# A graph network on one core: setup work of ScalarE and the first sums re-timed over the counting stage

### What does this kernel compute?

```python
h = jnp.maximum(_layernorm(x, axis=-1), 0.0)
def step(h, _):
    messages = h[col] @ W_msg.T + b_msg                 # row, col = src, dst
    agg = jax.ops.segment_sum(messages, row, num_segments=3125)
    gi = agg @ W_ih.T + b_ih
    gh = h @ W_hh.T + b_hh
    i_r, i_z, i_n = jnp.split(gi, 3, axis=-1)
    h_r, h_z, h_n = jnp.split(gh, 3, axis=-1)
    r = jax.nn.sigmoid(i_r + h_r)
    z = jax.nn.sigmoid(i_z + h_z)
    n = jnp.tanh(i_n + r * h_n)
    return (1.0 - z) * n + z * h, None
h, _ = jax.lax.scan(step, h, None, length=5)
return x + h
```

### Which lines change?

Seven things are moved; nothing is added to or left out of the computation, and the recurrent steps from the second on are untouched. The ReLU with the norm's scale runs for two chunks of `x` in each half batch from 0 to 9, where it ran for three from 0 to 6; the transposes of `x` begin a half batch later. First messages come every fifth half batch (was every second), with their second part two half batches behind the first, all in bank 6. The sign sums stand at 36, 39, 42 and 44 (were 32, 33, 34, 34), the product of their check at 46 (was 35), the flag behind round 12 (was 9). Early sums begin at half batch 24 (was 28) and may follow their chunk's counts by 9 half batches (was 14); the tiles of banks 6 and 7 come behind six chunks (was bank 7 behind three). The scratch is laid out in another order, and the waits of the transposing DMAs follow it: chunks 4 and 5 lie over `xs`, chunk 6 over the edge windows, chunk 7 over `small`.

```diff
-    H0_BEFORE = {2: (0, 1, 2), 3: (3, 4, 5), 4: (6,)}
+    H0_BEFORE = {2: (0,), 3: (1, 2), 4: (3,), 5: (4,), 6: (5,), 7: (6,)}
...
-    FLAG_AFTER = 9
+    FLAG_AFTER = 12
-    RELU_AT = {b: range(6 + 3 * b, min(9 + 3 * b, NX)) for b in range(7)}
+    RELU_AT = {b: range(6 + 2 * b, min(8 + 2 * b, NX)) for b in range(10)}
-    XT_AT, MSG_AT, SIGNS_AT, NVAL_AT = 4, 13, 32, 35
-    SUMS_FROM, LEAD, QUOTA, BANK7_LATE = 28, 14, 2, 3
+    XT_AT, MSG_AT, MSG_EVERY, MSG_REST, SIGNS_AT, NVAL_AT = 5, 13, 5, 2, 36, 46
+    SUMS_FROM, LEAD, QUOTA, LATE_CHUNKS = 24, 9, 2, 6
...
+        xs = carve(NX * H).rearrange("p (k f) -> p k f", f=H)
+        dst_i = carve(NG * CAP, i32).rearrange("p (g e) -> p g e", g=NG)
+        src_i = carve(NG * CAP, i32).rearrange("p (g e) -> p g e", g=NG)
         small = carve(50)
...
-        xs = carve(NX * H).rearrange("p (k f) -> p k f", f=H)
...
-        init_bank = [(0, 1, 6)[j % 3] for j in range(NT)]
+        init_bank = [6] * NT
...
                 if k == EARLY_AT:
+                    sp.wait_ge(xT_ready, NXT)
+                if k == EARLY_AT + 2:
+                    sp.wait_ge(keyT_ready, NG)
+                if k == EARLY_AT + 3:
                     sp.wait_ge(nval_summed, 1)
-                    sp.wait_ge(xT_ready, NXT)
...
-                if MSG_AT <= b < MSG_AT + 2 * NT and (b - MSG_AT) % 2 == 0:
-                    j = (b - MSG_AT) // 2
+                if MSG_AT <= b < MSG_AT + MSG_EVERY * NT and (b - MSG_AT) % MSG_EVERY == 0:
+                    j = (b - MSG_AT) // MSG_EVERY
                     hi_part(j, j, init_bank[j], featT0)
-                if MSG_AT < b <= MSG_AT + 2 * NT and (b - MSG_AT) % 2 == 1:
-                    lo_of_first((b - MSG_AT) // 2)
+                if MSG_AT <= b < MSG_AT + MSG_EVERY * NT and (b - MSG_AT) % MSG_EVERY == MSG_REST:
+                    lo_of_first((b - MSG_AT) // MSG_EVERY)
                 if b == SIGNS_AT:
                     act.wait_ge(keys_ready, NG)
                     sum_signs(0, cl_f[0:BG])
-                if b == SIGNS_AT + 1:
+                if b == SIGNS_AT + 3:
                     act.wait_ge(signs_summed, 1)
                     sum_signs(1, cl_f[0:BG, :, 0:P])
-                if b == SIGNS_AT + 2:
+                if b == SIGNS_AT + 6:
                     act.wait_ge(signs_summed, 2)
                     sum_signs(2, cl_f[0:BG, 0:NG - 1, P:CAP])
+                if b == SIGNS_AT + 8:
                     act.wait_ge(signs_summed, 3)
                     sum_signs(3, cl_f[0:BG, NG - 1:NG, P:CAP])
...
-                if j >= 3:
-                    pe.wait_ge(msg_lo, j - 2)
+                if j >= 1:
+                    pe.wait_ge(msg_lo, j)
...
-            late = acc0_tile(7)
-            SUMS = [(k, part, j) for k in range(BANK7_LATE) for part in range(2) for j in range(EARLY) if j != late]
-            SUMS += [(k, part, late) for k in range(BANK7_LATE) for part in range(2)]
-            SUMS += [(k, part, j) for k in range(BANK7_LATE, NCH - HELD) for part in range(2) for j in range(EARLY)]
+            late = (acc0_tile(6), acc0_tile(7))
+            SUMS = [(k, part, j) for k in range(LATE_CHUNKS) for part in range(2) for j in range(EARLY) if j not in late]
+            SUMS += [(k, part, j) for k in range(LATE_CHUNKS) for part in range(2) for j in late]
+            SUMS += [(k, part, j) for k in range(LATE_CHUNKS, NCH - HELD) for part in range(2) for j in range(EARLY)]
...
-                if b == SUMS_FROM:
-                    pe.wait_ge(msg_lo, NT)
```

More of the change, by code:

```diff
@@ L143, in gnn_gated_recurrent_kernel @@
         seg_f = carve(NG * SEG).rearrange("p (g e) -> p g e", g=NG)
-        dst_i = carve(NG * CAP, i32).rearrange("p (g e) -> p g e", g=NG)
-        src_i = carve(NG * CAP, i32).rearrange("p (g e) -> p g e", g=NG)
         cl_f = carve(NG * CAP).rearrange("p (g e) -> p g e", g=NG)
@@ L977, in first_rest @@
                                  start=False, stop=True, skip_group_check=True).then_inc(msg_rest, 1)
-            late = acc0_tile(7)
-            SUMS = [(k, part, j) for k in range(BANK7_LATE) for part in range(2) for j in range(EARLY) if j != late]
-            SUMS += [(k, part, late) for k in range(BANK7_LATE) for part in range(2)]
-            SUMS += [(k, part, j) for k in range(BANK7_LATE, NCH - HELD) for part in range(2) for j in range(EARLY)]
+            late = (acc0_tile(6), acc0_tile(7))
+            SUMS = [(k, part, j) for k in range(LATE_CHUNKS) for part in range(2) for j in range(EARLY) if j not in late]
+            SUMS += [(k, part, j) for k in range(LATE_CHUNKS) for part in range(2) for j in late]
+            SUMS += [(k, part, j) for k in range(LATE_CHUNKS, NCH - HELD) for part in range(2) for j in range(EARLY)]
             def early_sum(k, part, j):
-                if (k, part, j) == (0, 0, late):
+                if (k, part, j) == (0, 0, late[0]):
+                    pe.wait_ge(msg_lo, NT)
+                if (k, part, j) == (0, 0, late[1]):
                     pe.wait_ge(flag_ready, 1)
@@ L1004, in _ @@
                     edge_key_transposes(KEYS_AT[b])
[L1005 to L1008, removed]
+                if MSG_AT <= b < MSG_AT + MSG_EVERY * NT and (b - MSG_AT) % MSG_EVERY == 0:
+                    first_messages((b - MSG_AT) // MSG_EVERY)
+                if MSG_AT <= b < MSG_AT + MSG_EVERY * NT and (b - MSG_AT) % MSG_EVERY == MSG_REST:
+                    first_rest((b - MSG_AT) // MSG_EVERY)
                 if b == NVAL_AT:
```

### What does the profiler show before the change?

How to read it: one execution, slowest core, us unless ns; L and a number is a source line. 1 busy time by engine, 2 the same in 40 slices (tenths; PEclk the granted TensorE clock), 3 DMA queues, 4 the chain that set the end, 5 groups by cost and what they waited for, 6 DMA issues and landing times.

```text
span 659.2 us, 8333 instructions
## 1 busy us (share of the span) xinstructions
PE 604.3 (92%) x3378; PEld 314.6 (48%) x3378; DVE 305.4 (46%) x488; ACT 221.8 (34%) x409; POOL 30.0 (5%) x36
## 2 busy tenths in 40 slices
PE   2288898988899999999999999999999999999994
PEld 1165555555554454444454444455444454444452
DVE  5979799999953750222251222233222223022225
ACT  0599666666635430111141111121111112111112
POOL 2482000000000000000000000000000000000000
PEclk9999899999999999999999999999999999999999
DMA  5159777877670211000031000031000014300001
GB/s 132 39 98 203 122 136 145 150 137 136 130 151 1 48 34 20 1 1 0 1 64 36 0 0 0 0 64 36 0 0 0 0 27 73 97 1 16 17 16 54
DMA packets 124157, 36.01 MB, mean 55 GB/s; under 512 B 115707, under 2 KB 122906, under 8 KB 124124
## 3 DMA queue, kind: packets, MB, share of 16 engines
q1 hardware_dynamic: 123404, 33.94, 27.1%
q0 software_dynamic: 720, 1.61, 1.0%
HBM read 5.28 MB, written 1.60 MB: 10 GB/s over the span
## 4 chain that ended last, share of the span: by engine, by line
PE 71%; DVE 20%; ACT 4%; DMA 3%; issue 2%; ACTq 0%; DVEq 0%; SPq 0%
PE ps L1079 40%; DVE adj L599 16%; PE ps L1042 4%; PE ps L1049 4%; PE ps L1043 4%; PE ps L1045 4%; PE ps L1048 4%; PE ps L1046 4%; PE ps L962 3%; PE ps L992 2%; ACT adj L787 1%; PE ps L954 1%; DMA adj<-msgs 1%; DMA adj<-in_dst_dram,adj 1%; ACT msgs L806 1%
## 5 line engine op out<-in xcount | busy, mean ns | idle before, releaser
L1079 PE MATMUL ps<-adj,msgs 126*128 126x504 f16 (+2 forms) x1400 | 270.2, 352 | 0.0
L1079 PEld LDWEIGHTS ps<-adj,msgs 126*128 126x128 f16 (+1 forms) x1400 | 127.0, 98 | 143.9 <-issue 12.8
L641 DVE SCALAR_TENSOR_TENSOR work<-ps,cols,work 128x504 f32<-128x504 f32 (+1 forms) x35 | 23.8, 681 | 286.7 <-ACT work L844 286.5
L599 DVE TENSOR_TENSOR adj<-work,adj 128x3072 f16<-128x3072 f16 (+1 forms) x129 | 138.3, 1140 | 6.4 <-PE ps L954 6.4
L854 ACT ACTIVATE work<-ps,cols 128x504 f32<-128x504 f32 (+1 forms) x28 | 17.7, 632 | 282.0 <-PE ps L1049 250.8
L954 PE MATMUL ps<-adj 128*128 128x150 f16 x972 | 82.4, 224 | 19.4 <-DVE adj L599 14.8
L954 PEld LDWEIGHTS ps<-adj 128*128 128x128 f16 x972 | 65.3, 100 | 63.2 <-DVE adj L599 25.9
L992 PE MATMUL ps<-adj,msgs 126*128 126x504 f16 x288 | 84.3, 380 | 0.0
L806 ACT ACTIVATE msgs<-ps 128x450 f16<-128x450 f32 x132 | 70.9, 543 | 33.2 <-PE ps L954 31.1
L647 DVE TENSOR_TENSOR work<-hT,work 128x504 f32<-128x504 f32 (+1 forms) x35 | 21.8, 624 | 28.7 <-ACT work L848 28.7
L962 PE MATMUL ps<-hT,WmT 128*128 128x504 f32 (+1 forms) x70 | 32.8, 549 | 0.0
(11 more groups left out here) (122 smaller groups left out, 377.0 us busy)
## 6 DMA issues: line engine op xcount, KB each, us to landing
msgs<-in_x_dram SPq DMA_DIRECT2D x1, 1512.0 KB
out_dram<-msgs SPq DMA_DIRECT2D x6, 252.0 KB
msgs<-msgs SPq DMA_TRANSPOSE x28, 3.2
adj<-msgs SPq DMA_TRANSPOSE x19, 5.7
adj<-in_L_gnn_W_ih_dram SPq DMA_DIRECT2D x1, 192.0 KB, 3.2
adj<-in_L_gnn_W_hh_dram SPq DMA_DIRECT2D x1, 192.0 KB, 3.4
adj<-in_dst_dram,adj POOLq DMA_INDIRECT x10, 2.8
msgs<-adj SPq DMA_TRANSPOSE x7, 4.2
```

Of the source, the lines that this page charges most:

```text
L599: ins = nc.vector.tensor_tensor(slot[q][:, at:at + rows * width].rearrange("p (t j d) -> p t j d", t=rows, d=2), key.broadcast_to(shape), ...
L1079: last = nc.tensor.matmul(bank[:, 0:w], msgs[0:ROWS[k], mpart(0, k, part):mpart(0, k, part) + H], adj[0:ROWS[k], k * RS + TW * j:k * RS + ...
```

### How long did it take before?

| what | value |
|---|---|
| time, median of 3 runs | 662.99 us (661.1 to 663.54) |
| profiled execution, its own time | 661.1 us |
| its span | 659.2 us |
| TensorE busy (matmul) | 604.3 us, 92% |
| VectorE busy | 305.4 us, 46% |
| ScalarE busy | 221.8 us, 34% |
| one-hot codes (L599, to `adj`), VectorE | 129 instructions, 138.3 us |
| count matmuls (L954), TensorE | 972 instructions, 82.4 us |
| early sums (L992), TensorE | 288 instructions, 84.3 us |

### What was predicted before the run?

The prediction took VectorE's one-hot codes to bound the counting stage; 0.85 + 3.8 - 1.0 + 1.7 = 5.4 us off 663.0 gave 657.7 us, with a range of 654.5 to 661.8 us.

### Did it help?

The edit saved 0.93% of the run time.

The changed kernel takes 656.59 us (median of 4 runs, 656.03 to 657.62) against 663.26 us for the kernel before on the same chip; the ratio is 0.9907, 95% interval 0.9887 to 0.9927, thus 4.8 to 7.5 us less. The profiled execution took 656.9 us, its span is 655.1 us (before: 661.1 and 659.2).

What follows compares the result with a forecast made beforehand.

Steps and rivals of the forecast that it cites:

- VectorE bounds the stage, its idle time is what can be won: Counting stage, 77.7 to 162 us: VectorE busy for all 84.3 us, so gains come from its earlier idle time and leftover sums.
- The waits for half batches 7 and 11 shrink by 0.85 us only: VectorE's 3.13 and 0.81 us waits for counts behind ScalarE's copies: 0.85 us saved, the first mostly lengthening the second.
- 3.8 us of waits for the flag and the held-up counts go, 1 us comes back: VectorE's waits of 2.54 us for the flag and 1.30 us for counts vanish; 1 us is given back.
- the 1 us: Half batches 36 to 46: guessed loss as messages, signs and denser sums share them and ScalarE is about as loaded as VectorE.
- The reading of the flag's row: VectorE's waits: 2.54 us taken as for the flag, 1.30 us as for counts held up behind the flag's sign sums.
- Eight sums fewer behind the last half batch, 1.7 us: After the last half batch: the shorter lead leaves 16 sums instead of 24, saving 1.7 us.
- TensorE's slack: Counting stage: TensorE has 8.1 us of slack in 84.3, so earlier sums should not hold up VectorE.
- VectorE waits four times: Ahead of the full stretch: VectorE waits 3.13 and 0.81 us for counts, 2.54 for the flag, 1.30 for held-up counts.
- The other side, a lead too short for the transposing DMA: Lead of 9: sums wait for the DMA, half a microsecond in ten chunks, ending about 664 us; no separate chance given.

### Why was the prediction right, and what it had wrong?

The kernel became faster, by 6.7 us of 663.3 (interval of the ratio 0.9887 to 0.9927), where 5.4 us were forecast. The main cause is that the sign sums of ScalarE, with their check's product and flag, no longer hold up the counting stage. With these three alone put back as they were, the kernel took 659.4 us instead of 656.6 (ratio to before 0.9958 instead of 0.9907), and VectorE waited 4.93 us near 70 to 78 us instead of 1.18. That is about half of the gain: 2.8 of 6.7 us by the medians, 0.0051 of 0.0093 by the ratios, and 3.55 of 5.59 us in the traces, counted from VectorE's first one-hot round to the first product of the recurrent steps. The sign sums act on two paths: ScalarE's copies of the counts come late behind them (1.8 and 1.2 us apart before, where VectorE makes a half batch in 0.84 us), and TensorE stands 2.06 us at the check's product, which waits for the last of them. Which path costs how much was not measured, as the product moved with the sums in every run; an estimate from the rows gives the product's wait 0.7 us.

The forecast's terms add to 5.35 us. Those that it named came to 4.90 us in the traces (0.62, 2.66 and 1.62), and 0.78 us came from waits that it had left out; that the total fits so well is in part luck.

- **VectorE bounds the stage, its idle time is what can be won.** Right. From 77.7 to 162 us it is busy for all of the 84.3 us before and after.
- **The waits for half batches 7 and 11 shrink by 0.85 us only**, because ScalarE must do nearly the same work by then. Right in kind: 3.94 us became 3.32, and the round for half batch 11 starts 0.62 us earlier, counted from the first round; ScalarE has no idle time from 33 to 43 us in either trace. The first wait did turn into a longer second one, 0.62 and 2.70 us. The normalisations were never put back alone; with them, sign sums, flag and lead put back together, the kernel took 663.6 us against 663.4 before. So these parts together hold the whole gain within the noise of about 1 us, but the share of the normalisations by itself was not measured.
- **3.8 us of waits for the flag and the held-up counts go, 1 us comes back.** The size was right, 2.66 us net against 2.8, but by luck: the 1 us was a guess, and 1.18 us of waits came. Its reason is borne out in part, since with the first messages back at every second half batch, away from the sign sums, the waits near 73 us fall to 0.21 us. The reading of the flag's row was wrong: the prediction took 2.54 us as the flag's own and 1.30 us as that of the sums. With the sign sums packed again and their product behind them, but the flag left three rounds later, VectorE still waited 0.48 and 2.91 us, for counts. With the flag back too it was 4.93 us in all. So moving the flag without the sign sums renames most of this wait; the other 1.54 us went with TensorE's clock, which fell at the stall in one trace and not in the other, and whether the flag's place brings that about is open.
- **Eight sums fewer behind the last half batch, 1.7 us.** Right: 16 were left where 24 were, the stretch from VectorE's last round to the first recurrent product fell from 13.58 to 11.96 us, and with the old lead put back it was 13.59 us.
- **TensorE's slack (8.1 us in the 84.3 from 77.7 to 162 us) carries the earlier sums without holding up VectorE.** This step failed. It took the slack from a stretch without messages and sign sums. Between 69 and 78 us TensorE also has message products and waits for ScalarE, and there the denser sums cost VectorE 0.7 us (waits of 1.18 us, 0.48 with the old lead). Behind 165 us it went the other way: 0.77 us of waits with the new lead, 1.55 before and 1.15 with only the old lead put back. All in all the shorter lead gains 1.3 us in the traces; the times (656.6 us, and 657.9 with the old lead) agree, but their intervals overlap.
- **VectorE waits four times.** It waited twice more, 1.15 and 0.40 us, behind 165 us. The prediction left these out, and 0.78 us of the gain lies there.
- **The messages' new place has no term of its own.** Spread to every fifth half batch they run into the sign sums, which the prediction had only in its guess of 1 us. With them back at every second one the trace reaches the first recurrent product 0.8 us earlier. This part of the change costs a little, by one trace against one; the time of that single run, 656.1 us, is within the spread of the changed kernel's.
- **The other side, a lead too short for the transposing DMA**, did not come: no sum waits for a DMA in the trace after. Its price was mis-added as well: half a microsecond in ten chunks is 5 us, which would end at 662.7 us and not at 664.
- **The traces against the times.** Up to the first recurrent product the traces show 5.96 us, the spans 4.1 us. The difference is TensorE's clock in the last 10 us: after 3.25 us without work four transposes took 1.09 us after and 0.63 us before, and from there to the end it cost 1.86 us. Part of this is chance between executions: two executions of one kernel, with only the sign sums and their product put back, took 9.50 and 8.78 us there, and the change does not touch that code. That all of the 1.86 us is chance is not shown. The prediction had no term for it. The medians differ by 6.7 us, since most executions of the kernel before are some 2 us longer than the traced one (ten of 14 took 663.0 to 663.9 us, the traced one 661.1). Where those 2 us lie is not known, as none of them was traced, but the clock has to do with them: of 23 executions of the kernel before, the 17 that took 662.4 us or more had a mean granted clock of 0.987 to 0.990, the six that took 660.6 to 661.2 us had 0.992 to 0.995. The four of the changed kernel had 0.992 to 0.995. So a part of the 6.7 us may be clock that the changed kernel loses less often; no run here separates it.

### What carries over to other kernels?

A side job of an engine costs nothing on average and a whole stall where it is packed: 3.5 us of ScalarE in three half batches of 0.84 us each stopped three engines that depend on each other at two half batches' distance. An instruction that needs the side job's result holds up all that stands behind it on its own engine: the product right behind the sign sums cost TensorE 2.06 us of standing still. As a rule to try, not one that these runs prove: spread such jobs so that each engine stays under the period of the bounding one within every few iterations, and do not spread two of them onto the same iterations. A wait that the profile names after one semaphore may hide another behind it: ask what the engine would have waited for next, before you count the wait as the gain of removing the first.

### What was not expected of the hardware?

TensorE's granted clock falls in short stretches even though it is idle for no more than 2.2 us at a time, and not at the same place in each execution. The mean was 0.65 to 0.66 from 72.8 to 77.7 us in three traces, after 2.06, 2.15 and 2.17 us of idle time, but 1.00 in two traces of another kernel after 2.15 us. It was 0.69 from 38 to 43 us in one kernel after idle times of 1.15 and 1.09 us. In one of the two traces of the kernel with only the sign sums and their product packed it was 0.71 from 43 to 48 us, after idle times of 0.72, 0.72, 0.35, 0.20 and 0.34 us; the other trace has the same five and 1.00. The slow stretches run at the lower level, 1.2 GHz: a pair of sums takes 1.00 us instead of 0.59, a message product 2.01 us instead of 1.08. When the clock fell at the stall, it cost about 1.5 us on the path, by one pair of traces.

The column of the granted clock does not show every slow stretch. In all eight traces it is 1.00 from 33 to 38 us, but up to 36 us or later the durations are those of the lower level. Timeline of TensorE after, four transposes each time:

```profile
34.60 1.08 PE L939 MATMUL ps<-ident,adj 128*128 128x128 f32 x4
...
39.04 0.63 PE L939 MATMUL ps<-ident,adj 128*128 128x128 f32 x4 [0.72 <-ACT hT L796]
```

The kernel before runs them in 1.09 us as late as at 40.41 us, with 1.00 in the column. Early in a kernel the durations are the safer sign.

The Trainium skill, "TensorE: Matmul & The Clock Gate", section "Part 1: The HAM clock gate (the "warmup" mystery)", says that the throttled state is the default, that activity releases it, and that the number of slow matmuls at a kernel's start varies from run to run of the same kernel. The traces agree: the changed kernel's transposes go from 1.08 to 0.63 us as its work goes on, and of two executions of the kernel with only the sign sums and their product packed one has the third group of four transposes at 0.63 us and the other at 0.89 us. The same kind of variation shows far behind the start, in the 9.50 and 8.78 us that these two took from their last four transposes to the end.
